# A wavelet mix on one core: four opening pairs in four sets of banks, a scale table in 24 copies on two engines, the bias rows on another queue, the last store in three pieces, and a loop edge at another place

## The diff under test

Four pairs of the first group are analysed into four different sets of PSUM banks, so PE's wait for `scaled` between them is gone, and one wait for all four stands ahead of group 0. The scale table is built in 24 copies, 12 on POOL and 12 on DVE, where POOL made 72. Sixteen matmuls on a zeroed tile run ahead of the first analysis. The twelve DMAs that put the bias rows into `stack_sb` are issued by SP, behind the load of slot 1, and no longer by ACT. The last slot is stored in three pieces: ten nodes, then two windows of the other eight, then the other two. `synthesise_second` of LATE is called at the end of its group instead of at the start of the next one; within a turn PE's order stays as it was, and the edge of the hardware loop lies behind these ten matmuls instead of ahead of them.

```diff
 def component_runs():
 
-    cols = []
-    for half in range(2 * PART_WINDOWS):
-        cols += [i for i, _ in half_columns(half)[0:HALF]]
-    cols += [i for i, _ in half_columns(0)[HALF:]]
     first = 0
-    for i, run in itertools.groupby(cols):
-        n = len(list(run))
-        yield first, n, i
-        first += n
+    for shared in (True, False):
+        for i in range(COMPONENTS):
+            n = HALO[i] if shared else CORE[i] - HALO[i]
+            if n:
+                yield first, n, i, shared
+            first += n
...
+        WARM_UP = 8
+        LAST_NODES = PAIRS * 2
...
+        first_banks = [[coefs_ps[:, 0, :], coefs_ps[:, 1, :]], [proj_ps[0][:, 0, :], proj_ps[0][:, 1, :]],
+                       [proj_ps[1][:, 0, :], proj_ps[1][:, 1, :]], [synth_ps[0][:, :], synth_ps[1][:, :]]]
...
+        def build_scale(engine, part):
+            own = scale_sb[:, part, 0:SEAM].rearrange("c (h k) -> c h k", h=2 * PART_WINDOWS)
+            for c, n, i, shared in component_runs():
+                weight = comp_sb[:, i:i + 1]
+                if shared:
+                    engine.tensor_copy(scale_sb[:, part, SEAM + c:SEAM + c + n], weight.to_broadcast([PAIR, n]))
+                last = engine.tensor_copy(own[:, :, c:c + n],
+                                          weight.unsqueeze(2).to_broadcast([PAIR, 2 * PART_WINDOWS, n]))
+            return last
...
             sp.wait_ge(consts_loaded, 16 * 2)
-            for k in range(1, SLOTS - 1):
+            load_slot(1)
+            sp.wait_ge(rest_built, 2)
+            sp.wait_ge(bias_split, 2)
+            sp.wait_ge(cleared, 2)
+            for u in range(2):
+                for half in range(2):
+                    for part in range(BIAS_PARTS):
+                        row = half * HALF + BIAS_AT + part
+                        sp.dma_start(stack_sb[u][row:row + 1, :].bitcast(fp32),
+                                     bias_parts[:, part, :].bitcast(fp32)).then_inc(stacks_set, 16)
+            for k in range(2, SLOTS - 1):
                 load_slot(k)
 
             for k in range(SLOTS_ALL):
                 turn, s = k // SLOTS, k % SLOTS
                 groups = turn * GROUPS + -(-(s + 1) * SLOT_PAIRS // PAIRS)
+                if k == SLOTS_ALL - 1:
+                    break
...
+            last_k, groups = SLOTS_ALL - 1, TURNS * GROUPS
+            (dram, slot), = slot_views(last_k, out_view, 0, SLOT_NODES - LAST_NODES)
+            sp.wait_ge(summed, (groups - 1) * WINDOWS)
+            sp.dma_start(dram, slot).then_inc(stored[SLOTS - 1], 16)
+            (dram, slot), = slot_views(last_k, out_view, SLOT_NODES - LAST_NODES, SLOT_NODES)
+            for done, first in ((2, 2), (4, 0)):
+                sp.wait_ge(summed, (groups - 1) * WINDOWS + done)
+                sp.dma_start(dram[:, first:first + 2, :], slot[:, first:first + 2, :]).then_inc(stored[SLOTS - 1], 16)
+
+            for s in range(SLOTS - 1):
                 sp.wait_ge(stored[s], TURNS * 16 * SLOT_DMAS)
+            sp.wait_ge(stored[SLOTS - 1], (TURNS - 1) * 16 * SLOT_DMAS + 16 * 3)
...
-            for part in range(PARTS):
-                for c, n, i in component_runs():
-                    last = nc.gpsimd.tensor_copy(scale_sb[:, part, c:c + n],
-                                                 comp_sb[:, i:i + 1].to_broadcast([PAIR, n]))
-            last.then_inc(scale_built, 1)
+            build_scale(nc.gpsimd, 0).then_inc(scale_built, 1)
...
+            pe.wait_ge(warm_cleared, 1)
+            for _ in range(WARM_UP):
+                for rows in half_rows:
+                    nc.tensor.matmul(proj_ps[0][:, rows.start // HALF, 0:HALF], warm_sb[rows, :], warm_sb[rows, 0:HALF],
+                                     start=True, stop=True, skip_group_check=True)
...
-                if not (first and local == 0):
+                bank = None
+                if first and g == 0:
+                    bank = first_banks[p]
+                else:
                     pe.wait_ge(scaled, (turn * GROUPS + g) * PAIRS + p)
                 cols = pair_cols(g, p)
...
-                    if not start:
-                        synthesise_second(*behind, LATE)
...
                     second_ahead(3)
+                    synthesise_second(turn, g, LATE)
 
             for p in range(PAIRS):
                 analyse_first(0, 0, p, True)
-                analyse_second(0, 0, p)
+                analyse_second(0, 0, p, True)
             pe.wait_ge(w_loaded, 2 * 16)
+            pe.wait_ge(scaled, PAIRS)
             turn_of(0, first=True)
             with nc.Fori(1, TURNS - 1, engines=(ENG.PE,), hint_back_edge=True, head_slot={ENG.PE: LOOP_SLOT}) as turn:
                 turn_of(turn)
             turn_of(TURNS - 1, last=True)
-            synthesise_second(TURNS - 1, GROUPS - 1, LATE)
...
-            act.wait_ge(rest_built, 2)
-            act.wait_ge(cleared, 2)
-            for u in range(2):
-                for half in range(2):
-                    for part in range(BIAS_PARTS):
-                        row = half * HALF + BIAS_AT + part
-                        act.dma_start(stack_sb[u][row:row + 1, :].bitcast(fp32),
-                                      bias_parts[:, part, :].bitcast(fp32)).then_inc(stacks_set, 16)
...
+            nc.vector.memset(warm_sb[:, :], 0.0).then_inc(warm_cleared, 1)
             nc.vector.memset(w_sb[:, :], 0.0).then_inc(cleared, 1)
...
-            dve.wait_ge(scale_built, 1)
-
-            def scale_pair(turn, g, p, first):
+            dve.wait_ge(comp_loaded, 2 * 16)
+            build_scale(nc.vector, 1).then_inc(scale_built, 1)
+            dve.wait_ge(scale_built, 2)
...
+                coefs = coefs_of(g, p)[:, 0:PARTS * PART_COLS].rearrange("c (two k) -> c two k", two=PARTS)
+                if opening and p == PAIRS - 1:
+                    for part in range(PARTS):
+                        last = nc.vector.tensor_tensor(coefs[:, part, :], first_banks[p][part][:, 0:PART_COLS],
+                                                       scale_sb[:, part, :], ALU.mult)
+                    last.then_inc(scaled, 1)
+                else:
+                    banks = proj_ps[p - 1] if opening and p > 0 else coefs_ps
+                    nc.vector.tensor_tensor(coefs, banks[:, :, 0:PART_COLS], scale_sb[:, :, :],
+                                            ALU.mult).then_inc(scaled, 1)
...
-                scale_pair(0, 0, p, True)
+            scale_pair(0, 0, 0, True, opening=True)
             dve.wait_ge(hi_built, 2)
             nc.vector.tensor_tensor(synthesis_lo[:, :], synthesis_sb[:, :], synthesis_hi[:, :].bitcast(fp32),
                                     ALU.subtract).then_inc(lo_built, 1)
             nc.vector.tensor_tensor(edge_lo[:, :], edge_sb[:, 1, :], edge_hi[:, 1, :].bitcast(fp32),
                                     ALU.subtract).then_inc(lo_built, 1)
+            scale_pair(0, 0, 1, True, opening=True)
             dve.wait_ge(bias_split, 1)
             nc.vector.tensor_tensor(bias_rest[:, :], bias_sb[:, :], bias_parts[:, 0, :].bitcast(fp32),
                                     ALU.subtract).then_inc(rest_built, 1)
+            scale_pair(0, 0, 2, True, opening=True)
             dve.wait_ge(bias_split, 2)
             nc.vector.tensor_tensor(bias_parts[:, 2, :], bias_rest[:, :], bias_parts[:, 1, :].bitcast(fp32),
                                     ALU.subtract).then_inc(rest_built, 1)
+            scale_pair(0, 0, 3, True, opening=True)
```

More of the change, by code:

```diff
@@ L170, in wavelet_mix @@
         w_sb = sb("w_sb", [PAIR, PAIR])
+        warm_sb = sb("warm_sb", [PAIR, PAIR])
         comp_sb = sb("comp_sb", [PAIR, COMPONENTS])
@@ L188, in wavelet_mix @@
         cleared = sem("cleared")
+        warm_cleared = sem("warm_cleared")
         analysis_loaded = sem("analysis_loaded")
@@ L288, in _ @@
                     load_slot(ahead)
-            for s in range(SLOTS):
+            last_k, groups = SLOTS_ALL - 1, TURNS * GROUPS
[7 more added lines that the diff above has]
+            for s in range(SLOTS - 1):
                 sp.wait_ge(stored[s], TURNS * 16 * SLOT_DMAS)
+            sp.wait_ge(stored[SLOTS - 1], (TURNS - 1) * 16 * SLOT_DMAS + 16 * 3)
         @block.gpsimd
@@ L336, in _, with analyse_half @@
         def _(pe):
+            pe.wait_ge(warm_cleared, 1)
[3 more added lines that the diff above has]
+                                     start=True, stop=True, skip_group_check=True)
             pe.wait_ge(analysis_loaded, 16)
-            def analyse_half(w, side, start, stop):
+            def analyse_half(w, side, start, stop, bank=None):
                 at = (w % PART_WINDOWS) * WINDOW + side * HALF
-                return lambda cols: nc.tensor.matmul(coefs_ps[:, w // PART_WINDOWS, at:at + HALF_COLS],
+                out = coefs_ps[:, w // PART_WINDOWS, :] if bank is None else bank[w // PART_WINDOWS]
+                return lambda cols: nc.tensor.matmul(out[:, at:at + HALF_COLS],
```

(29 more changed lines are left out.)

## The computation

```python
a = sig                                  # (batch*node*channel, 512)
for _ in range(3):
    a, d = _dwt(a); details.append(d)    # stride-2 convolutions, 8 taps
coeffs = [a] + details[::-1]
enh = [c * w[i] for i, c in enumerate(coeffs)]     # per-channel weight of the component
rec = enh[0]
for d in enh[1:]:
    rec = _idwt(rec[:, :d.shape[-1]], d)
return x + rec.reshape(B, N, D, T).transpose(0, 3, 1, 2) @ proj_w.T + proj_b
```

## The kernel as it stood

| | before |
|---|---|
| time, median of 3 (lowest to highest) | 2392.61 us (2391.41 to 2397.37) |
| profiled execution, own time | 2393.7 us |
| its span | 2391.8 us |
| PE busy, share of the span | 2340.1 us, 98% |
| PEld / ACT / DVE / POOL busy | 92% / 77% / 73% / 12% |
| DMA, mean | 184 GB/s |
| chain that ended last | PE 97%, issue 1%, DVE 1% |

### Profiler output for the unedited kernel

The page is one execution under the profiler, slowest core; times in us unless marked ns, Lnnn a source line. Parts: engine busy times, 40 slices in busy tenths (PEclk is TensorE's granted clock), DMA queues, the critical chain, the costliest instruction groups (busy, mean ns, idle before and its releaser), DMA issues.

```text
span 2391.8 us, 85183 instructions
## 1 busy us (share of the span) xinstructions
PE 2340.1 (98%) x33948; PEld 2193.8 (92%) x33948; DVE 1750.9 (73%) x2906; ACT 1830.6 (77%) x3938; POOL 290.7 (12%) x1111
## 2 busy tenths in 40 slices
PE   6999999999999999999999999999999999999997
PEld 5999999999999999999999999999999999999996
DVE  3777777777777777777777777777777777777775
ACT  2877777777777777777777777777777777777776
POOL 2111111111111111111111111111111111111110
PEclk9999999999999999999999999999999999999999
DMA  3446454454545445464464544544454454644643
GB/s 125 160 160 238 160 204 185 170 200 180 190 185 204 167 179 213 160 239 160 160 238 160 207 183 169 200 179 186 185 207 163 179 217 160 239 160 160 238 161 120
DMA packets 106678, 439.38 MB, mean 184 GB/s; under 512 B 6785, under 2 KB 8065, under 8 KB 106370
## 3 DMA queue, kind: packets, MB, share of 16 engines
q1 hardware_dynamic: 105232, 434.13, 48.2%
q10 hardware_dynamic: 1138, 0.30, 0.1%
HBM read 217.33 MB, written 217.06 MB: 182 GB/s over the span
## 4 chain that ended last, share of the span: by engine, by line
PE 97%; issue 1%; DVE 1%; POOL 0%; ACTq 0%; ACT 0%; DMA 0%; DVEq 0%
PE proj_ps L392 30%; PE coefs_ps L342 30%; PE synth_ps L421 11%; PE synth_ps L433 10%; PE synth_ps L444 6%; PE synth_ps L435 3%; PE synth_ps L423 2%; PE proj_ps L402 2%; PE synth_ps L446 2%; POOL scale_sb L298 0%; ACTq L526 0%; DMA comp_sb<-comp_w 0%; DVE proj_lo L611 0%; DVE coefs_sb L604 0%; ACT stack_sb L567 0%
## 5 line engine op out<-in xcount | busy, mean ns | idle before, releaser
L342 PEld LDWEIGHTS coefs_ps<-analysis_sb,x_sb 64*128 64x128 f32 x13248 | 958.5, 188 | 116.9 <-DVE coefs_sb L604 61.4
L342 PE MATMUL coefs_ps<-analysis_sb,x_sb 64*128 64x84 f32 x13248 | 1020.7, 270 | 25.4 <-DVE coefs_sb L604 18.2
L392 PE MATMUL proj_ps<-w_sb,coefs_sb 64*128 64x64 f32 x13248 | 876.7, 271 | 1.9 <-issue 0.9
L611 DVE TENSOR_TENSOR proj_lo<-proj_ps,proj_hi 128x512 fp32r<-128x512 f32 x828 | 567.4, 686 | 375.4 <-ACT proj_hi L536 375.4
L392 PEld LDWEIGHTS proj_ps<-w_sb,coefs_sb 64*128 64x128 f32 x13248 | 820.6, 189 | 4.6 <-issue 3.8
L604 DVE TENSOR_TENSOR coefs_sb<-coefs_ps,scale_sb 128x552 f32<-128x552 f32 x828 | 604.3, 730 | 230.7 <-PE coefs_ps L342 215.5
L536 ACT ACTIVATE proj_hi<-proj_ps 128x512 fp32r<-128x512 f32 x828 | 471.9, 596 | 190.3 <-PE proj_ps L402 157.9
L554 ACT ACTIVATE stack_sb<-proj_hi 20x512 fp32r<-20x512 f32 x621 | 390.9, 630 | 207.0 <-DVE proj_lo L611 201.9
L631 DVE TENSOR_TENSOR x_sb<-synth_ps,x_sb 128x512 f32<-128x512 f32 x828 | 530.9, 682 | 20.8 <-PE synth_ps L446 14.4
L307 POOL TENSOR_TENSOR coefs_sb<-coefs_sb 128x20 f32<-128x20 f32 x828 | 187.1, 226 | 1915.9 <-DVE coefs_sb L604 1915.9
L554 ACT ACTIVATE stack_sb<-proj_lo 20x512 fp32r<-20x512 f32 x621 | 390.5, 629 | 15.2
(11 more groups left out here) (46 smaller groups left out, 2827.2 us busy)
## 6 DMA issues: line engine op xcount, KB each, us to landing
out<-x_sb SPq DMA_DIRECT2D x184, 1152.0 KB, 6.7
x_sb<-x SPq DMA_DIRECT2D x182, 1152.0 KB, 11.7
x_sb<-x SPq DMA_DIRECT2D x1, 1024.0 KB, 8.5
x_sb<-x SPq DMA_DIRECT2D x1, 768.0 KB, 6.0
x_sb<-x SPq DMA_DIRECT2D x1, 512.0 KB, 4.2
stack_sb<-bias_parts ACTq DMA_DIRECT2D x12, 2.0 KB, 1.7
edge_sb<-edge_m ACTq DMA_DIRECT2D x1, 128.0 KB, 6.1
synthesis_sb<-synthesis_m ACTq DMA_DIRECT2D x1, 64.0 KB, 6.1
```

The source lines that it names most:

```text
L342: return lambda cols: nc.tensor.matmul(coefs_ps[:, w // PART_WINDOWS, at:at + HALF_COLS], x_sb[half_rows[side], w, cols], analysis_sb[half ...
L392: mm = nc.tensor.matmul(out_cols[:, :, p, :], coefs_of(g, p)[rows, own_cols(w)], w_sb[rows, rows].rearrange("k (h c) -> k h c", h=2), star ...
L611: nc.vector.tensor_tensor(proj_lo[w][:, :].rearrange(by_node, n=2), proj_of(w)[:, :, 0:NODE_COLS], proj_hi[w][:, :].bitcast(fp32).rearrang ...
```

## Expected

PE, busy for 98% of the span, was taken to bound the kernel. Opening 19 to 20 us, loop edges 2 and end 3.4 made about 25 us: 2392.6 - 25 = 2367.5 us, expected between 2359.5 and 2374.5 us.

## Measured

New time over old: 0.9862, so faster.

The changed kernel took 2361.94 us (median of 4, 2359.12 to 2363.61) beside 2394.85 us for the kernel before on the same chip: a ratio of 0.9862 with a 95% interval of 0.9844 to 0.9881, 32.9 us less. Its profiled execution took 2359.12 us, with a span of 2357.3 us, 34.5 us less than the span before.

The account below looks back on a forecast made before the run.

Parts of the forecast that it names:

- the opening: Everything up to the end of group 0: earlier start, no wait for ACT, earlier clock rise; 19 to 20 us less.
- The start of the first group: In the opening: four analyses back to back and a table ready by about 10 us start group 0 12.2 us earlier.
- The wait for ACT: In group 0: PE's 4.7 us wait while ACT issues twelve bias DMAs goes, with SP issuing them.
- The clock: In group 0: PE's clock rises after some 10 us of busy time, so the rest runs faster; 2 to 3 us net.
- The edge of the loop: At the loop's edges, 12.2 us over 20 turns, 0.61 us each: part may be hidden behind longer matmuls, counted as 2 us.
- The slower outcome that was feared: At the loop's edges: 2 us each instead of 0.61, only 20 us won elsewhere, about 2400 us; slower given 0.02.
- The end: After the last stores' issue: a last piece of 0.5 MB takes about 4.3 us instead of 7.7, 3.4 us less.

## Afterwards

### Why the prediction was right in its total and wrong in its parts

Forecast were 25 us less, 2367.5 us; measured were 32.9 us less, 2361.94 us. The main cause is twofold: the opening gave 16.6 us, and the loop's edge gave 18.5 us, 0.92 us in each of 20 turns. With the edge alone moved, the kernel before fell from 2394.33 to 2376.06 us; with everything but the edge it fell to 2375.78 us.

That the total came inside the range forecast, 2359.5 to 2374.5 us, is partly luck. Forecast were 19 to 20 us from the opening, 2 from the edge and 3.4 from the end; the traces show 16.6, 18.5 and -0.6. The edge gave 16.5 us more than was counted, and two misses the other way, of about 3 and 4 us, took part of that back. Without them the time would have been about 2351 us.

**The start of the first group: right.** From four analyses of 2.37 us in a row and a table ready at about 10 us, a start 12.2 us earlier was forecast; it was 12.8 us, at 15.01 us instead of 27.84. With the four pairs put back into one set of banks it was 20.50 us, so the quicker table is worth 7.3 us and the banks 5.5 us.

**The wait for ACT: right in kind, a little too large.** PE stood 4.7 us while ACT issued the bias DMAs, and all of it was expected to go. It fell to 0.83 us, 3.9 us less. With the DMAs given back to ACT, ACT's first copy came 5 us later, PE's wait was 2.29 us, and the second group came 2.3 us later. So the other queue is worth about 2.3 us; the rest goes without it. In that run ACT began to issue 0.8 us ahead of the first group, in the kernel before 2.3 us behind its start, which fits the rest but was not tried alone.

**The clock: wrong.** The rise of PE to its higher level was expected to come early enough in the first group for 2 to 3 us. It came at the same place of the program as before, so nothing was won: the 64x512 product that ends the first group's LATE unit took 0.39 us at 50.37 us before and 0.44 us at 33.73 us after, and 0.8 us ahead of it a product still took 0.62 us in both. But the place does not set it: with one set of banks the products took 0.39 us three products earlier, and with the DMAs given back to ACT still 0.62 us at that end. What sets it is open. The sixteen early matmuls do not bring it forward: without them the products got faster at 34.1 us.

**The edge of the loop: the term that was mis-sized.** The step was that behind longer matmuls part of the edge's 12.2 us may be hidden, counted as 2 us. All of it was hidden, 18.5 us. It was also taken too small, as the 12.2 us in which PE stood idle: a turn is 0.92 us shorter, not 0.61. At one edge of the kernel before 0.62 us were lost where 0.42 us show as idle, because the rest lies under the record of the matmuls ahead of the gap. And 0.18 us of the 0.92 lie in groups away from the edge, some of which took up to 0.5 us longer; this went when the edge alone was moved, but why is not shown. The number of long matmuls ahead of the edge shows what hides it: with none of the ten ahead of it a turn takes 101.68 us in the kernel before and 101.56 us with the edge put back, with four of them 101.04 us, with all ten 100.75 us. What PE's sequencer does at the edge no row shows; shown is that its time passes behind work that stands right ahead of it. On this the Trainium skill, "Runtime: NRT & Kernel Launch", section "Instruction fetch mechanics", says that a taken branch whose target is not loaded makes the engine wait until the target has been fetched. The trace agrees in so far as the wait, 0.61 us a turn, stands at the branch and is put down to "issue"; whether it is a fetch was not tried.

The slower outcome that was feared, an edge of 2 us because the loop now begins with an analysis that waits for two semaphores, did not come: a turn that begins with that analysis is the shortest of all that were run.

**The end: right in kind, and lost again.** The last store was expected to land 3.4 us sooner, from an estimate of 4.3 us for a piece of 0.5 MB that no row was given for; from its issue to the end it took 3.2 us instead of 7.7. What the forecast left out is the last turn ahead of it: there DVE stood for 3.39 us for no shown cause (1.83 us in the kernel before), PE waited, and its clock fell (granted 0.79 for the next 4 us). From the last group of the loop to the end of the last addition it took 121.2 us, before 116.1. One execution of each of eight kernels was traced: this stretch took 116.1 and 116.4 us in the kernel before and with the edge alone moved, and 118.0 to 121.8 us in the six that have the rest of the change. So the change appears to lengthen it by 2 to 6 us; which part of it does so, and why, is open, and no run put the old store back alone.

### What to carry to other kernels

Where a loop's edge costs time on the engine that bounds the kernel, rotate the loop: put the edge behind a stretch of long instructions. The order of the work stays, and the cost, multiplied by all turns, can vanish; here ten matmuls hid it and four hid about two thirds. Measure it by the period of a turn, not by the idle time. In an opening, look for what is done in many small copies ahead of the first result, and for an engine that issues DMAs when it should be copying. Add up the parts of a forecast against the trace even when the total is right.

### What the runs showed that was not expected

- The edge of the loop cost 0.92 us a turn, of which the row of waits showed 0.61 us.
- Ten long matmuls ahead of the edge hid it almost fully: the group across the edge takes 11.23 us from transpose to transpose, the groups on either side 11.23 and 11.21 us, the others 11.18 us.
- The granted clock is given as 1.00 for the first 33 us of the changed kernel, while the same 64x512 matmul took 0.62 us there and 0.39 us later: the durations show PE's lower level where the clock's row does not.
- From the last group of the loop to the end it took 121.3 to 125.1 us in the eight kernels traced, 3.8 us apart, and repeated times of the changed kernel are 4.5 us apart. A single time therefore cannot tell apart changes of a few us in the opening; the start of the group in the trace can.
